# Attention with a mixture of experts: normalisation behind the row maxima, transpositions moved, two batches' query stacks by DMA

## The chip, the cores and the metric

The kernel runs on one core of one Trainium2 chip. The metric is the device time of one execution in microseconds (us).

## The reference

Four batches of 256 rows x (width 128) are normalised and attend over 512 context rows, with 16 heads of width 8. An output product and a residual follow, then a second layer normalisation and a feed-forward part of eight gated experts (the two best of eight, by rank) and one shared expert.

```python
energy = jnp.einsum('nqhd,nkhd->nhqk', q, k)
energy = jnp.where(mask == 0, jnp.float32(-1e+20), energy)
attn = jax.nn.softmax(energy / np.float32(np.sqrt(D)), axis=3)
out = jnp.einsum('nhqk,nkhd->nqhd', attn, v).reshape(N, Lq, H * D)
return out @ W_out.T + b_out
...
x = x + _L0_xattn_ref(ctx_1024, ctx_1024, _layernorm(x, axis=-1), mask_Bx1xSxS2_ik1, L0_xattn_W_out, L0_xattn_b_out)
x = x + _L0_ffn_ref(_layernorm(x, axis=-1), L0_ffn_gate_w, L0_ffn_gate_bias, L0_ffn_w1, L0_ffn_w2, L0_ffn_w3, L0_ffn_sw1, L0_ffn_sw2, L0_ffn_sw3)
```

The softmax is the exact one, with its row maximum.

## The kernel before

Every engine has its own written-out program in `build`, and semaphores tie them. The attention is done in 16 steps (`STEPS`): step n is batch b = n // 4 with head group g = n % 4 of four heads. A step has four tiles u = 0 to 3 (`KT`).

**Scores are computed twice.** The max scores (`max_scores`, L1162) have queries in the rows; VectorE adds the mask and takes the row maximum (`row_max`, L859), 128 x 512 at a time, two (c = 0, 1) per tile. They run `LOOK` = 7 tiles ahead of the tile that TensorE works on for the second scores (`scores`, L1203), which have the keys in the rows, get the mask by a product with the identity (`masked`, L1217), and go to ScalarE for the exponential (L528). Query and key are stacked from three bf16 parts each (24 bits in all), and the row maximum enters as three more rows of the query stack. For this GpSimd splits the maxima of step n + 1 in three parts (`shift_parts`, L695 to L701) into `q_wide`, TensorE transposes them (`shift`, L1112, at u = 1 of step n), and ScalarE copies them into `q_st` (L465).

**Values.** The product of step n - 1 with the values (`values`, L1232) is done in step n behind tiles 0 and 1. It writes PSUM bank `PVB`. ScalarE copies the result (L472), TensorE transposes it ahead of tile 3 (L1241), and VectorE's `normalize` (reciprocal L868, product L872 into `o_nat`) reads the transposed half of the bank. The next `values` wait for it:

```python
if tiles[0] == 0:
    pe.wait_ge(v_placed, CG * (n + 1))
    if n:
        pe.wait_ge(on_ok, n)
```

`normalize` stands in step n at u = 3 (`TURN_AT`), between the two row maxima of that tile.

**Misc operations.** `misc_ops(n, u, place)` lists small TensorE operations behind a tile: place a is ahead of a values product, b behind it. They are: the shift transposes; `turn`, the transposition of the query stack of half a batch (eight 128 x 128 blocks, L1104; ScalarE copies it, L458); `oT`, the transposes of the attention output (L1116); `wout`, the output product (L1122); `xT`, the transposes of the second normalisation's rows (L1126); `gate`, the gate product (L1132). Max scores and misc operations share three PSUM banks in turn (`RING`); each waits until the third one before it has been read, through `taken(earlier[...])`. So the max product behind a misc operation waits for later maxima than one behind another max product.

**Query stacks.** GpSimd normalises the next batch's rows, casts the high parts (`q_high`) at g = 0, and makes the lower parts (`q_low`, L660 to L665) at g = 1, behind `shift_parts(n + 1)`. Then heads 0 to 7 are transposed by TensorE (`turn` at g = 1, u = 3), heads 8 to 15 by two DMA transposes on SP's queue (`turn_q`, L362). The first max product of the next batch is in tile u = 1 of g = 2. At the end of a step GpSimd makes the low part of an expert's weights in some steps (`w_low`, L726); VectorE turns masks into numbers at (2, 0), (6, 0), (10, 0) (L842) and at (1, 0), (3, 0), (7, 0).

The expert part behind the attention is TensorE's products in three parts (L1247), up to the end.

Of the kernel before, what the change touches and what calls it, by code (L numbers as in the profile page):

```python
# [29 lines left out]
P = 128  # L30
B, SQ, D, SK = 4, 256, 128, 512
HEADS, DH = 16, 8
GH = 4
GROUPS = HEADS // GH
STEPS = B * GROUPS
KT = SK // P
QT = SQ // P
# [19 lines left out]
CG = 2  # L57
PAIRS = HEADS // CG
# [16 lines left out]
LOOK = 7  # L75
TILES = KT * STEPS
# [34 lines left out]
def build(nc, x, ctxT, ctx, mask, maskT, wo, bo, gateT, gbias, ffn, cst, idb, outT, comb):  # L111
    with ExitStack() as st:
# [6 lines left out]
        def sems(name, n=2):  # L119
            return [sem(f"{name}{i}") for i in range(n)]  # L120
# [108 lines left out]
        k_preset, kw_preset, qw_preset, qw_blank = sems("k_preset", B), sem("kw_preset"), sem("qw_preset"), sem("qw_blank")  # L229
        v_placed, v_zero, mask0_ok, mask_ok = sem("v_placed"), sem("v_zero"), sem("mask0_ok"), sem("mask_ok")  # L230
        mt_ok, ms_in = sem("mt_ok"), sem("ms_in")
        q_turned = sems("q_turned", B)
        kp_chain, kp_ok = sem("kp_chain"), sem("kp_ok")
        kw_high, kw_low, kw_turned, k0_ok, k0_half = (
            sem("kw_high"), sem("kw_low"), sem("kw_turned"), sem("k0_ok"), sem("k0_half"))
# [34 lines left out]
        def misc_ops(n, u, place):  # L270
            b, g = divmod(n, GROUPS)
            at = (g, u, place)
            ops = []
            if (u, place) == (1 if n else 2, "b") and n + 1 < STEPS:
                ops.append(("shift", n + 1))
            if b + 1 < B:
                ops += {(1, 3, "b"): [("turn", 2 * b + 2)]}.get(at, [])
            if b:
                ops += {(1, 0, "a"): [("oT", b - 1)], (1, 1, "a"): [("wout", b - 1)], (2, 0, "b"): [("xT", b - 1)],
                        (2, 3, "a"): [("gate", b - 1)]}.get(at, [])  # L280
            if (n, u, place) == CWT0:
                ops.append(("cwT", 0))
            return ops
# [7 lines left out]
        TURN_AT = 3  # L291
# [33 lines left out]
        def _(sp):  # L325
# [32 lines left out]
            def turn_q(b):  # L358

                sp.wait_ge(qp_ok, b)  # L360
                for t in range(QT):
                    sp.dma_start(q_st[b][:, PAIRS // 2:, P * t:P * (t + 1)],  # L362
                                 q_wide[b % 2][:, t, HEADS // 2:].rearrange("p h w -> p (h w)"), transpose=True
                                 ).then_inc(q_turned[b], 16)

            swap_halves(0)
            stack_k(1)
# [236 lines left out]
        def _(pool):  # L604
# [49 lines left out]
            def q_low(b):  # L654

                src, part = q_source(b)
                pool.wait_ge(qp_chain, 6 * b - 5)
                if b == 1:
                    pool.wait_ge(qw_low, 5)
                G.tensor_tensor(q_rest[:], src, part[0][0], ALU.subtract).then_inc(qp_chain, 1)  # L660
                pool.wait_ge(qp_chain, 6 * b - 2)
                for dst in part[1]:
                    G.tensor_copy(dst, q_rest[:]).then_inc(qp_chain, 1)
                pool.wait_ge(qp_chain, 6 * b)
                G.tensor_tensor(part[2][0], q_rest[:], part[1][0], ALU.subtract).then_inc(qp_ok, 1)  # L665
# [73 lines left out]
            for n in range(STEPS):  # L739
# [3 lines left out]
                if g == 0:  # L743
                    if b + 1 < B:
                        if b == 0:
                            pool.wait_ge(x_in, 16)
                        deviation(0, b + 1)
                        center(0, b + 1)
                        q_high(b + 1)
                    if n == 0:  # L750
                        for k in range(1, GROUPS):
                            place_v(k)
                    elif n + GROUPS - 1 < STEPS:
                        place_v(n + GROUPS - 1)
                if g == 1:
                    if b + 1 < B:
                        q_low(b + 1)
                    if b:
                        deviation(1, b - 1)
                        center(1, b - 1)  # L760
                    else:
                        G.memset(k_st[2][:].bitcast(U32), MINUS_ONES).then_inc(k_preset[2], 1)
# [40 lines left out]
        def _(dve):  # L803
# [177 lines left out]
            for n in range(STEPS):  # L981
                b, g = divmod(n, GROUPS)
                for u in range(KT):
                    for c in range(CG):
                        if KT * n + u + LOOK < TILES:
                            row_max(*divmod(KT * n + u + LOOK, KT), [c])
                        if (u, c) == (TURN_AT, 0) and n:
                            normalize(n - 1)
                    for op in misc_ops(n, u, "a"):
                        misc_use(*op)  # L990
                    for op in misc_ops(n, u, "b"):
# [83 lines left out]
        def _(pe):  # L1075
# [6 lines left out]
            def taken(op):  # L1082

                if op:
                    what, i = op
                    pe.wait_ge(READ[what], i // 2 + 2 if what == "turn" and i > 1 else i + 1)
                    if op == ("xT", B - 1):
                        pe.wait_ge(xl_ok, B)

# [49 lines left out]
            def max_scores(n, w, groups=range(CG)):  # L1139
# [3 lines left out]
                if w == 0 and groups[0] == 0:  # L1143
                    if b == 0:
                        pe.wait_ge(k0_ok, g + 1)
                        if g < 2:
                            pe.wait_ge((k0_half, q0_half)[g], 1)
                    elif g == 0:
                        pe.wait_ge(k_stacked[b], 16 * CG * SLOTS)
                    if b and g == GROUPS // 2:  # L1150
                        pe.wait_ge(q_turned[b], 16 * QT)
                    elif g % 2 == 0:
                        pe.wait_ge(q_ok, b + g // 2 + 1 + (b > 0))
                for c in groups:
                    r = CG * tile + c
                    if tile >= LOOK:
# [275 lines left out]
```

## Time and profile before

| | |
|---|---|
| median of 3 runs | 215.56 us (215.4 to 215.74) |
| the profiled execution's own time | 215.52 us |
| its span in the trace | 213.7 us |
| busy: TensorE, VectorE, ScalarE, GpSimd | 197.5, 164.4, 143.7, 131.0 us |
| max scores on TensorE (L1162) | 256 x 391 ns |
| row maxima on VectorE (L859) | 128 x 686 ns |
| granted TensorE clock | full over the whole span |
| DMA packets, bytes | 18122, 19.70 MB |

In the traces PE is TensorE, PEld its weight loads, DVE VectorE, ACT ScalarE, POOL GpSimd, SP the engine that only issues DMAs (SPq is its queue). Matmuls overlap, so the start of one group to the start of the next tells what it costs, not the sum of its durations. The idle time before an instruction stands in brackets with what ended it. The busy share is an average; what holds an engine at one place is read from the timeline.

### The profile page before, as it was taken

The numbers are of one execution on the slowest core, as the hardware profiler recorded it, in microseconds if no ns is written. First come the engines' busy times: TensorE is split into PE (matmuls) and PEld (weight loads), VectorE is DVE, ScalarE is ACT, GpSimd is POOL, SyncE is SP. The second block draws the span as 40 slices with busy tenths as digits, with TensorE's granted clock in tenths as the row PEclk, the third lists the DMA queues.
The fourth block names the chain that finished last, engine by engine and source line by source line (L and its number), as shares of the span: only waits on it lengthen the run. The fifth ranks groups of instructions, "written<-read, shape, count | busy, mean of one in ns | idle before, by whom it ended". The sixth has DMA issues, their size and how long they took to land.

```text
span 213.7 us, 5559 instructions
## 1 busy us (share of the span) xinstructions
PE 197.5 (92%) x2142; PEld 125.2 (59%) x2142; DVE 164.4 (77%) x420; ACT 143.7 (67%) x178; POOL 131.0 (61%) x219
## 2 busy tenths in 40 slices
PE   1899899999999999999999999999989999999992
PEld 1564444454545544455454545787778888888871
DVE  5999988989898898987889801589976658767673
ACT  4673778978788777887888868567545544655541
POOL 6067997789897968936416700685705756577640
PEclk9999999999999999999999999999999999999999
DMA  5745999535057320240000005220004511322003
GB/s 173 250 99 96 283 326 214 168 83 175 3 88 235 100 77 3 49 127 6 0 3 3 0 6 148 76 74 25 2 3 149 173 51 54 131 70 67 0 0 98
DMA packets 18122, 19.70 MB, mean 92 GB/s; under 512 B 4720, under 2 KB 12720, under 8 KB 18096
## 3 DMA queue, kind: packets, MB, share of 16 engines
q1 hardware_dynamic: 17488, 18.95, 31.6%
q10 hardware_dynamic: 608, 0.39, 0.7%
q8 instruction: 17, 0.28, 0.5%
q14 instruction: 9, 0.07, 0.1%
HBM read 14.59 MB, written 0.56 MB: 71 GB/s over the span
## 4 chain that ended last, share of the span: by engine, by line
PE 58%; DVE 26%; issue 5%; POOL 4%; ACT 4%; DMA 2%; POOLq 0%; DVEq 0%; ACTq 0%
PE ps L1247 28%; DVE junk L859 15%; PE ps L1232 11%; PE ps L1162 5%; PE ps L1203 3%; PE ps L1217 3%; PE ps L1112 2%; DMA vN<-in_ctx 2%; DVE g_p L1024 1%; DVE o_nat L872 1%; PE ps L1122 1%; DVE prob L1019 1%; DVE k_st L1024 1%; POOL xhat L626 1%; PE ps L1116 1%
## 5 line engine op out<-in xcount | busy, mean ns | idle before, releaser
L859 DVE CUSTOM_DVE_ANT_0 junk<-ps,mask_b 128x512 bf16<-128x512 f32 x128 | 81.7, 686 | 11.1 <-PE ps L1162 10.9
L528 ACT ACTIVATE prob<-ps 128x1024 f32<-128x1024 f32 x64 | 65.4, 1025 | 18.6 <-PE ps L1217 16.5
L791 POOL TENSOR_TENSOR prob<-prob 128x512 f32<-128x512 f32 x32 | 43.6, 1382 | 38.9 <-ACT prob L546 29.5
L1162 PE MATMUL ps<-k_st,q_st 51*64 51x512 bf16 x256 | 41.5, 391 | 4.2 <-DVE rmax L859 3.0
L1247 PE MATMUL ps<-xn_p,w_p 128*128 128x512 f32 x168 | 42.9, 399 | 0.0
L1203 PE MATMUL ps<-q_st,k_st 51*64 51x256 bf16 x512 | 40.9, 277 | 0.0
L1247 PEld LDWEIGHTS ps<-xn_p,w_p 128*128 128x128 f32 x168 | 30.8, 188 | 6.9 <-issue 0.4
L1232 PE MATMUL ps<-prob,v_st 128*32 128x256 f32 x512 | 34.1, 385 | 0.2 <-ACT prob L528 0.2
L546 ACT ACTIVATE prob<-ps 128x1024 f32<-128x1024 f32 x17 | 17.5, 1029 | 17.2 <-PE ps L1247 15.3
L1162 PEld LDWEIGHTS ps<-k_st,q_st 51*64 51x64 bf16 x256 | 13.6, 104 | 22.5 <-issue 10.9
L1217 PE MATMUL ps<-mask_t,identb 64*64 64x512 bf16 x128 | 24.8, 377 | 0.0
L1217 PE MATMUL ps<-mask_s,identb 64*64 64x512 bf16 x128 | 24.6, 377 | 0.0
L1232 PEld LDWEIGHTS ps<-prob,v_st 128*32 128x32 f32 x512 | 13.5, 109 | 14.5 <-issue 7.3
L695 POOL CAST q_wide<-rmax 128x8 bf16<-128x8 f32 x16 | 5.6, 352 | 18.6 <-DVE rmax L859 18.6
L1203 PEld LDWEIGHTS ps<-q_st,k_st 51*64 51x64 bf16 x512 | 15.9, 105 | 1.7 <-issue 1.3
L1019 DVE TENSOR_TENSOR ps<-prob,ps 128x1024 f32<-128x1024 f32 x11 | 13.5, 1228 | 2.9 <-POOL prob L791 2.4
L1272 PE MATMUL ps<-identb 128*128 128x256 bf16 x48 | 8.8, 323 | 4.5 <-DMA identb<-in_idb 4.5
L1217 PEld LDWEIGHTS ps<-mask_s,identb 64*64 64x64 bf16 x128 | 12.5, 106 | 0.0
L1217 PEld LDWEIGHTS ps<-mask_t,identb 64*64 64x64 bf16 x128 | 12.2, 106 | 0.0
L1247 PE MATMUL ps<-xn_p,k_st 128*128 128x512 f32 x48 | 12.1, 395 | 0.0
L1247 PE MATMUL ps<-k_st,w_p 128*128 128x512 f32 x42 | 11.2, 402 | 0.8 <-DVE k_st L1024 0.8
L1024 DVE TENSOR_TENSOR k_st<-ps,k_st 128x1024 fp32r<-128x1024 f32 x5 | 6.1, 1225 | 7.1 <-ACT k_st L553 7.1
(139 smaller groups left out, 330.6 us busy)
## 6 DMA issues: line engine op xcount, KB each, us to landing
prob<-comb_dram SPq DMA_DIRECT2D x16, 256.0 KB, 3.3
w_raw<-in_ffn SPq DMA_DIRECT2D x9, 384.0 KB, 3.5
k_st<-k_part SPq DMA_DIRECT2D x36, 64.0 KB
mask_i<-in_mask SPq DMA_DIRECT2D x4, 512.0 KB, 5.3
mask_ti<-in_maskT SPq DMA_DIRECT2D x4, 512.0 KB, 6.1
mask_s<-mask_t SPq DMA_DIRECT2D x8, 128.0 KB, 3.1
vN<-in_ctx SPq DMA_DIRECT2D x1, 768.0 KB, 8.4
kT<-in_ctxT SPq DMA_DIRECT2D x1, 512.0 KB, 8.7
```

The lines of the kernel that those rows point to most:

```text
L528: nc.scalar.activation(prob[n % 2][:, u].rearrange("p j q -> p (j q)"), ps[:, bank:bank + 2, :].rearrange("p a q -> p (a q)"), ACT.Exp, sc ...
L546: nc.scalar.activation(sil[v % 2], ps[:, H1(v):H1(v) + MT, :].rearrange("p m t -> p (m t)"), ACT.Silu).then_inc(sil_ok, 1)
L791: G.tensor_tensor(own, own, cb[k % 3], ALU.mult).then_inc(scaled_ok, 1)
L859: V.tensor_tensor_reduce(out=junk[:, (CG * tile + c) % 3, :], in0=ps[:, max_bank(n, w, c), :], in1=mask_b[:, QT * b + t, :], scale=1.0, sc ...
L1019: V.tensor_tensor(product(v), sil[v % 2], ps[:, bank:bank + MT, :].rearrange("p m t -> p (m t)"), ALU.mult).then_inc(gat_ok, 1)
L1024: V.tensor_tensor(g_p[v % 2][1].rearrange("p m t -> p (m t)"), product(v), g_p[v % 2][0].bitcast(F32).rearrange("p m t -> p (m t)"), ALU.s ...
L1162: ins = T.matmul(ps[half:half + RG, max_bank(n, w, c), :], rows(q_st, b, c)[:, 2 * g + i, P * t + half:P * t + half + RG], rows(k_st, b, c ...
L1203: T.matmul(ps[half:half + RG, 2 * (u % 2) + c, SQ * i:SQ * (i + 1)], rows(k_st, b, c)[:, 2 * g + i, P * u + half:P * u + half + RG], rows( ...
L1217: ins = T.matmul(ps[half:half + RG, 2 * (u % 2) + c, :].rearrange("p (i q) -> p i q", i=2), identb[RG * c:RG * (c + 1), 0, RG * c:RG * (c ...
L1232: ins = T.matmul(ps[32 * j:32 * j + 32, PVB, 0:SQ], v_st[:, n % GROUPS, u, j, :], prob[n % 2][:, u, j, :], start=(u == 0), stop=(u == KT - 1),
L1247: ins = T.matmul(ps[:, bank, :], lhs[a], rhs[b], start=start and k == 0, stop=stop and k == 2, skip_group_check=True)
L1272: T.matmul(ps[:, PVB, 0:2 * P], identb[:, 0, :], identb[:].rearrange("p a b -> p (a b)"), start=True, stop=True)
```

## The change

- `normalize(n - 1)` stands behind both row maxima of u = 3, no longer between them.
- `oT` goes from place a to place b of (g = 1, u = 0): behind the values product. `xT` goes from (2, 0, b) to (2, 1, b): behind the values product and the shift transposes of the next tile.
- For batches 2 and 3 heads 0 to 7 too are transposed by DMA; `turn` is left for batches 0 and 1. The first max products of these batches wait for the DMA.
- The subtraction that starts the lower parts goes to the end of the g = 0 step, ahead of `shift_parts(n + 1)` of the g = 1 step; the rest (`q_lower`) stays.

```diff
+        q_turned = sems("q_turned", 2 * B)
...
-            if b + 1 < B:
-                ops += {(1, 3, "b"): [("turn", 2 * b + 2)]}.get(at, [])
+            if b == 0:
+                ops += {(1, 3, "b"): [("turn", 2)]}.get(at, [])
             if b:
-                ops += {(1, 0, "a"): [("oT", b - 1)], (1, 1, "a"): [("wout", b - 1)], (2, 0, "b"): [("xT", b - 1)],
+                ops += {(1, 0, "b"): [("oT", b - 1)], (1, 1, "a"): [("wout", b - 1)], (2, 1, "b"): [("xT", b - 1)],
                         (2, 3, "a"): [("gate", b - 1)]}.get(at, [])
...
                 sp.wait_ge(qp_ok, b)
-                for t in range(QT):
-                    sp.dma_start(q_st[b][:, PAIRS // 2:, P * t:P * (t + 1)],
-                                 q_wide[b % 2][:, t, HEADS // 2:].rearrange("p h w -> p (h w)"), transpose=True
-                                 ).then_inc(q_turned[b], 16)
+                for half in range(2):
+                    for t in range(QT):
+                        if b > 1 or half:
+                            sp.dma_start(q_st[b][:, PAIRS // 2 * half:PAIRS // 2 * (half + 1), P * t:P * (t + 1)],
+                                         q_wide[b % 2][:, t, HEADS // 2 * half:HEADS // 2 * (half + 1)]
+                                         .rearrange("p h w -> p (h w)"), transpose=True).then_inc(q_turned[2 * b + half], 16)
...
                 G.tensor_tensor(q_rest[:], src, part[0][0], ALU.subtract).then_inc(qp_chain, 1)
+
+            def q_lower(b):
+
+                src, part = q_source(b)
                 pool.wait_ge(qp_chain, 6 * b - 2)
...
                     elif n + GROUPS - 1 < STEPS:
                         place_v(n + GROUPS - 1)
+                    if b + 1 < B:
+                        q_low(b + 1)
                 if g == 1:
                     if b + 1 < B:
-                        q_low(b + 1)
+                        q_lower(b + 1)
...
-                    for c in range(CG):
-                        if KT * n + u + LOOK < TILES:
-                            row_max(*divmod(KT * n + u + LOOK, KT), [c])
-                        if (u, c) == (TURN_AT, 0) and n:
-                            normalize(n - 1)
+                    if KT * n + u + LOOK < TILES:
+                        row_max(*divmod(KT * n + u + LOOK, KT))
+                    if u == TURN_AT and n:
+                        normalize(n - 1)
...
-                    if b and g == GROUPS // 2:
-                        pe.wait_ge(q_turned[b], 16 * QT)
+                    if g == 0 and b > 1 or g == GROUPS // 2 and b:
+                        pe.wait_ge(q_turned[2 * b + g // 2], 16 * QT)
```

The order on the engines, at three places. VectorE in step 1, tile 3, before and then after; each pair ISA is one row maximum (`junk` is its scrap output, `rmax` the maximum):

```order
L859 ISA junk,rmax<-ps,mask_b 128x512 [waits max_scored]
L859 ISA rmax 128x1
L868 RECIPROCAL rsum<-ps 128x8 [waits pvt_ok]
L872 TENSOR_TENSOR o_nat<-ps,rsum 128x2x32 [waits rsum_ok]
L859 ISA junk,rmax<-ps,mask_b 128x512 [waits max_scored]
L859 ISA rmax 128x1
```

```order
L867 ISA junk,rmax<-ps,mask_b 128x512 [waits max_scored]
L867 ISA rmax 128x1
L867 ISA junk,rmax<-ps,mask_b 128x512 [waits max_scored]
L867 ISA rmax 128x1
L876 RECIPROCAL rsum<-ps 128x8 [waits pvt_ok]
L880 TENSOR_TENSOR o_nat<-ps,rsum 128x2x32 [waits rsum_ok]
```

The normalisation has moved behind the second maximum, in all steps from 1 to 14 in which there are maxima.

GpSimd from the end of step 0 to step 1, before and then after (`s_rest` and `rmax` belong to the split of the shifts, `q_rest` to the lower parts):

```order
L712 COPY v_st<-vN 128x4x2x8 x6
L695 CAST q_wide<-rmax 128x2x4 [waits shift_ok,max_taken]
L697 TENSOR_TENSOR s_rest<-rmax,q_wide 128x8 [waits sp_chain]
L699 CAST q_wide<-s_rest 128x2x4 [waits sp_chain]
L701 TENSOR_TENSOR q_wide<-s_rest,q_wide 128x2x4 [waits sp_chain]
L660 TENSOR_TENSOR q_rest<-xhat,q_wide 128x256 [waits qw_low,qp_chain]
L663 CAST q_wide<-q_rest 128x32x8 [waits qp_chain]
```

```order
L718 COPY v_st<-vN 128x4x2x8 x6
L662 TENSOR_TENSOR q_rest<-xhat,q_wide 128x256 [waits qw_low,qp_chain]
L701 CAST q_wide<-rmax 128x2x4 [waits shift_ok,max_taken]
L703 TENSOR_TENSOR s_rest<-rmax,q_wide 128x8 [waits sp_chain]
L705 CAST q_wide<-s_rest 128x2x4 [waits sp_chain]
L707 TENSOR_TENSOR q_wide<-s_rest,q_wide 128x2x4 [waits sp_chain]
L669 CAST q_wide<-q_rest 128x32x8 [waits qp_chain]
```

The subtraction has moved ahead of the four operations of the split.

TensorE in step 6, from the values product behind tile 1 to the second max product of tile 2, before and then after (`xhat` is read by xT):

```order
L1232 MATMUL ps<-prob,v_st 32x256 [waits exp_ok]
L1232 MATMUL ps<-prob,v_st 32x256 x7
L1112 MATMUL ps<-identb,q_wide 128x128 [waits sp_ok,xn2_ok]
L1112 MATMUL ps<-identb,q_wide 128x128 x3
L1162 MATMUL ps<-k_st,q_st 64x512 [waits max_taken,exp_ok]
L1162 MATMUL ps<-k_st,q_st 64x512
L1203 MATMUL ps<-q_st,k_st 64x256 x4
L1162 MATMUL ps<-k_st,q_st 64x512 [waits max_taken]
```

```order
L1239 MATMUL ps<-prob,v_st 32x256 [waits exp_ok]
L1239 MATMUL ps<-prob,v_st 32x256 x7
L1119 MATMUL ps<-identb,q_wide 128x128 [waits sp_ok,max_taken]
L1119 MATMUL ps<-identb,q_wide 128x128 x3
L1133 MATMUL ps<-cs,xhat 128x128 [waits norm_ok1,max_taken]
L1133 MATMUL ps<-cs,xhat 128x128
L1169 MATMUL ps<-k_st,q_st 64x512 [waits max_taken,exp_ok]
L1169 MATMUL ps<-k_st,q_st 64x512
L1210 MATMUL ps<-q_st,k_st 64x256 x4
L1169 MATMUL ps<-k_st,q_st 64x512 [waits shift_ok]
```

xT now follows the shift transposes, and the second max product waits for ScalarE's copy of the shifts (`shift_ok`).

## Rows read from the trace of the kernel before

**Rows 1.** Of the page: busy time of the engines; the chain that ended last, by engine.

```profile
PE 197.5 (92%) x2142; PEld 125.2 (59%) x2142; DVE 164.4 (77%) x420; ACT 143.7 (67%) x178; POOL 131.0 (61%) x219
...
PE 58%; DVE 26%; issue 5%; POOL 4%; ACT 4%; DMA 2%; POOLq 0%; DVEq 0%; ACTq 0%
```

**Rows 2.** Timeline of TensorE, step 7 to 8: start us, us, instruction, [idle before].

```profile
73.66 0.40 PE L1162 MATMUL ps<-k_st,q_st 51*64 51x512 bf16 x2
...
74.62 1.07 PE L1232 MATMUL ps<-prob,v_st 128*32 128x256 f32 x16
...
77.54 0.38 PE L1112 MATMUL ps<-identb,q_wide 128*128 128x128 bf16 x4
```

**Rows 3.** Timeline of VectorE, the same stretch.

```profile
73.31 0.69 DVE L859 CUSTOM_DVE_ANT_0 junk<-ps,mask_b 128x512 bf16<-128x512 f32 x1
...
73.93 0.20 DVE L868 RECIPROCAL rsum<-ps 128x8 f32<-128x8 f32 x1
74.16 0.23 DVE L872 TENSOR_TENSOR o_nat<-ps,rsum 128x64 f32<-128x64 f32 x1
```

**Rows 4.** Timeline of TensorE, step 6 to 7 (gate).

```profile
67.97 0.40 PE L1162 MATMUL ps<-k_st,q_st 51*64 51x512 bf16 x2 [0.48 <-DVE rmax L859]
```

**Rows 5.** Timeline of TensorE, step 5 to 6 (row transposition of batch 2).

```profile
59.05 0.62 PE L1104 MATMUL ps<-identb,q_wide 128*128 128x128 bf16 x8
...
60.53 0.40 PE L1162 MATMUL ps<-k_st,q_st 51*64 51x512 bf16 x2 [0.48 <-DVE rmax L859]
...
61.09 1.07 PE L1232 MATMUL ps<-prob,v_st 128*32 128x256 f32 x16
62.09 0.44 PE L1126 MATMUL ps<-cs,xhat 128*128 128x128 f32 x2
...
64.24 0.40 PE L1112 MATMUL ps<-identb,q_wide 128*128 128x128 bf16 x4
```

**Rows 6.** Timeline of TensorE, step 8 to 9 (output transposes).

```profile
81.26 0.44 PE L1116 MATMUL ps<-cs,o_nat 128*128 128x128 f32 x2 [0.35 <-DVE rmax L859]
81.63 1.07 PE L1232 MATMUL ps<-prob,v_st 128*32 128x256 f32 x16
```

**Rows 7.** Timeline of GpSimd in step 1: split of the shifts, subtraction.

```profile
28.13 0.22 POOL L695 CAST q_wide<-rmax 128x8 bf16<-128x8 f32 x1
...
29.00 0.23 POOL L701 TENSOR_TENSOR q_wide<-s_rest,q_wide 128x8 bf16<-128x8 f32 x1
29.17 0.72 POOL L660 TENSOR_TENSOR q_rest<-xhat,q_wide 128x256 f32<-128x256 f32 x1
```

**Rows 8.** Timeline of TensorE: shift transposes of steps 1, 3 and 14.

```profile
29.39 0.38 PE L1112 MATMUL ps<-identb,q_wide 128*128 128x128 bf16 x4 [0.27 <-POOL q_wide L701]
...
43.07 0.38 PE L1112 MATMUL ps<-identb,q_wide 128*128 128x128 bf16 x4 [0.47 <-POOL q_wide L701]
...
119.73 0.38 PE L1112 MATMUL ps<-identb,q_wide 128*128 128x128 bf16 x4
```

**Rows 9.** Timeline of GpSimd, step 5 to 6: weights' low part, split of the shifts.

```profile
60.46 1.82 POOL L726 TENSOR_TENSOR w_p<-w_raw,w_p 128x768 fp32r<-128x768 f32 x1
62.23 0.68 POOL L695 CAST q_wide<-rmax 128x8 bf16<-128x8 f32 x1
...
63.56 0.24 POOL L701 TENSOR_TENSOR q_wide<-s_rest,q_wide 128x8 bf16<-128x8 f32 x1
```

**Rows 10.** Timeline of VectorE, step 6: the turned mask.

```profile
61.61 1.21 DVE L842 TENSOR_SCALAR mask_t<-mask_ti 128x1024 bf16<-128x1024 int32 x1
```

**Rows 11.** SP's queue; issue of the transposes; landing of batch 2's, and of all six.

```profile
57.83 3.16 SPq L362 DMA_TRANSPOSE q_st<-q_wide  x2
...
L362 SPq DMA_TRANSPOSE q_st<-q_wide x6: 1222/1260/1895, 31.7 to 87.3; - x6
...
DMA to landing us min/median/max: 3.2/3.4/3.7
...
DMA to landing us min/median/max: 2.4/3.4/4.8
```

More of the change, by code:

```diff
@@ L231, in build @@
         mt_ok, ms_in = sem("mt_ok"), sem("ms_in")
-        q_turned = sems("q_turned", B)
+        q_turned = sems("q_turned", 2 * B)
         kp_chain, kp_ok = sem("kp_chain"), sem("kp_ok")
@@ L1085, in taken @@
                     what, i = op
-                    pe.wait_ge(READ[what], i // 2 + 2 if what == "turn" and i > 1 else i + 1)
+                    pe.wait_ge(READ[what], i + 1)
                     if op == ("xT", B - 1):
@@ L1149, in max_scores @@
                         pe.wait_ge(k_stacked[b], 16 * CG * SLOTS)
-                    if b and g == GROUPS // 2:
-                        pe.wait_ge(q_turned[b], 16 * QT)
+                    if g == 0 and b > 1 or g == GROUPS // 2 and b:
+                        pe.wait_ge(q_turned[2 * b + g // 2], 16 * QT)
                     elif g % 2 == 0:
-                        pe.wait_ge(q_ok, b + g // 2 + 1 + (b > 0))
+                        pe.wait_ge(q_ok, 2 * b + g // 2 + 1)
                 for c in groups:
```

## The prediction

> **What bounds the kernel now.** I read the page first: TensorE is busy for 92% of the span, VectorE for 77% [rows 1]. In the chain that ended last VectorE still has 26% and GpSimd 4% [rows 1]. So TensorE is not alone; in the attention part (18 to 128 us) it is held, here and there, by a row maximum or by a split of the shifts. Then I read the timelines of TensorE, VectorE and GpSimd side by side, step by step. Step n has tiles u = 0 to 3; its shift transposes (L1112, for step n + 1) come at u = 1.
>
> A **plain** transition, step 7 to 8 [rows 2, 3]: the tile (8,0) begins at 73.66, the values product L1232 at 74.62, the shift transposes at 77.54. VectorE starts the first maximum of u = 3 at 73.31, the reciprocal at 73.93, and the product o_nat ends at 74.16 + 0.23 = 74.39. A maximum takes 0.61 to 0.62 from start to start (73.31 to 73.93). The values product waits for o_nat (the semaphore on_ok), so it has 0.23 us to spare today.
>
> A **gate** transition, 6 to 7 [rows 4]: a misc operation stands between u = 3 and the next tile. The ring of three PSUM banks then makes the second max product wait for the second maximum of u = 3, which stands behind the normalisation: 0.48 us of wait. The **turn** transition 5 to 6 has the same wait and eight transposes besides [rows 5]. In an **oT** transition (8 to 9) the output transposes wait 0.35 for that maximum [rows 6].
>
> **The change, part by part.** I follow the start of the tile behind the shift transposes, before against after.
>
> *Step 1, subtraction ahead of the split.* GpSimd's split ends at 29.00 + 0.23 = 29.23, the subtraction follows at 29.17 and takes 0.72, and TensorE's shift transposes had waited 0.27 for that split and began at 29.39 [rows 7, 8]. The split does not wait for a maximum here, so it comes 0.7 later: +0.70. The row transposition that stays in step 1 gives back 0.35, because its second max product no longer waits behind the normalisation (the like wait in [rows 5] is 0.48, here it is a little less). Net **+0.35**. In steps 5 and 9 the subtraction falls into a gap in which GpSimd waits for the maxima, and brings the end of the low parts forward, at no cost.
>
> *Normalisation behind both maxima, plain transitions.* The second maximum now runs from 73.93 to 74.54; o_nat ends 0.61 later than before, at 75.00, and the values product begins at 75.06 for 74.62: a new stall of 0.44. Cover: the shift transposes come 2.92 behind the values product in [rows 2], but 64.24 - 61.09 - 0.37 = 2.78 where nothing holds them [rows 5] (0.37 for one pair of fp32 transposes: 81.26 to 81.63 in [rows 6]). So 0.14 of the stall is hidden by the split of GpSimd, and 0.30 is left. Steps 3, 7 and 11 are such: **+0.90**. In step 2 it costs nothing, as the next shift transposes (43.07) waited 0.47 for GpSimd [rows 8], and that work hangs on maxima that do not come later. Bounds of one stall: 0 where the shift waits by more than 0.44, and 0.50 where nothing is hidden and the semaphore is slow.
>
> *Output transposes behind the values.* The wait of 0.35 goes, but the values then wait for o_nat: the second maximum is ready 0.38 earlier (reciprocal and product), the normalisation adds 0.46, so they start at about 81.3 for 81.63, and the transposes add their 0.37 behind them. Next tile 82.64 for 82.63: **0** for steps 4, 8 and 12.
>
> *Gate transitions (6 and 10).* The second maximum comes 0.38 earlier, and o_nat is still ready before the values. But the moved row transposition xT now sits next to the shift transposes in the ring, so the second max product of u = 2 waits for ScalarE's copy of the shifts, by my estimate 0.15, mostly hidden by VectorE's run of maxima. I take -0.30 each: **-0.60**. Bounds -0.38 and -0.20.
>
> *Query stacks of batches 2 and 3 (transitions 5 and 9).* Eight transposes (0.62 [rows 5]) and the wait of 0.48 go, about 1.0 with the overlap; the plain stall of 0.44 comes. Values at 60.54 for 61.09, and since xT (62.09) is no longer ahead, TensorE reaches the shift transposes at 63.32 for 64.24. There it meets GpSimd: the low part of the weights runs 60.46 to 62.28, mask_t starts at 61.61 and lasts 1.21, the cast at 62.23 lasts 0.68 where the one at 28.13 lasts 0.22, and the split ends at 63.80 [rows 7, 9, 10]. With the weights' part about 0.3 earlier (the subtraction of 0.72 is out of the way, but statistics that GpSimd needs next do not come earlier) mask_t ends near 62.5, the split at 63.5, the shift transposes start at 63.6; xT comes behind them and the next tile starts at 64.31 for 64.57. So of 1.0 us saved only 0.26 is kept, twice: **-0.52**. Price of the cover: if GpSimd were free 0.3 earlier, it would be -0.56 each; if it gains nothing, +0.07.
>
> The stretched cast is VectorE and GpSimd holding each other up: 0.68 against 0.22, over when mask_t is over [rows 9, 10]. The Trainium skill (SBUF — State Buffer, "Who interferes with whom") says that a two-port VectorE operation and a GpSimd operation lock the shared port pair against each other for the whole instruction, and that the issue order decides who blocks. By that rule the absorption above holds as long as mask_t starts ahead of the cast, and the trace agrees.
>
> *The transposes by DMA.* For batch 2 they are issued when the low parts are done, 57.8 [rows 11]. The second lands 3.2 after its issue, which is 1.26 after the first (the median of an issue): 57.8 + 1.3 + 3.2 = 62.3. The first product that needs them is in tile (6,1), by the above at 61.5, plus what the terms ahead added (about 0.65): 62.2. That is no reserve at all, but 0.2 of delay is hidden under GpSimd's split. For batch 3 the landing takes less (2.4, the shortest [rows 11]). I cost it at 0; bounds 0 and, with the longest landing of 4.8, 57.8 + 1.3 + 4.8 = 63.9, a delay of 1.7, of which 1.4 shows. Two more issues on SP's queue (2.6 us) push load_w, the mask halves and the key stack back; they are needed a step or more later. ScalarE loses two copies that nothing waited for afterwards.
>
> *Step 14.* The plain stall is hidden by the split of GpSimd (119.73 [rows 8]) and by xT gone from ahead, but xT's 0.37 now stands behind a transposition that waits anyway: **+0.37**.
>
> Sum: 0.35 + 0.90 + 0 - 0.60 - 0.52 + 0.37 = **+0.50**. Behind 128 us TensorE runs the expert part as before and carries it to the end. The profiled execution took 215.52 (span 213.7); plus 0.50 is 216.0. The median of the runs shown is 215.56, so the two stand level.
>
> **Rivals.** (1) *No stall that counts, faster.* If the values product can slip by 0.44 without moving the shift transposes in steps 3, 7 and 11 as well, because GpSimd's split is later there than I think, 0.90 goes and -0.40 remains: 215.1. For it: step 2 is of that kind. Against: in [rows 2] the cover is 0.14. If the start term is smaller too, 214.8. (2) *The transposes come late, slower.* Tile (6,1) and tile (10,1) wait for the DMA; 1.4 in batch 2 and, with the longer landing, as much in batch 3: 216.0 + 1.4 to 2.8, some 217.4 to 218.8. It decides from a landing above 3.4 on in batch 2 and above about 3.5 in batch 3. For it: landings up to 4.8 [rows 11] and four in a row instead of two. Against: the two of the half that is needed first are also issued first, so what follows them in the queue comes too late to hold them. (3) *The terms cancel.* Each is a few tenths; GpSimd may free itself earlier in 5 and 9 (-0.56 each), or the gates bring 0.38: then 215.4 to 215.8, which no one can tell from no change.
>
> A rule speaks for the second rival: the Trainium skill (VectorE: DVE Perf Modes, "Rules for kernel authors") prefers TensorE for a 128x128 transpose where PSUM will do, and gives 1309 ns for one by DMA. By it eight such blocks of a first half, one after another, would take 10.5 us, an estimate from that page, and the tile would wait some 6 us. The trace disagrees: four blocks land 3.2 us after their issue [rows 11].
>
> **How the numbers follow.** A difference of 0.2%, 0.43 us, is about what a measurement of this kernel can tell from none. Forecast 45%, first rival 22%, second 10%, third 20%, others 3%. The forecast's own spread (215.8 to 216.4) puts most of it above 215.99. Faster by over 0.2%: 0.23; within: 0.27; slower: 0.50. The range runs from 214.9 (rival 1) to 217.2 (a late transpose in one batch), and leaves out the worst of rival 2.
>
> **What would show it.** The values product in steps 3, 7 and 11 would start at once behind o_nat, 1.4 behind the tile's start for 0.96. The shift transposes of step 1 would start at 30.1. The wait of 0.48 would be gone in the gate transitions. In steps 6 and 10 the shift transposes would wait for GpSimd's split, with xT behind them. No product would wait for q_st longer than 0.2. If the shift transposes in steps 4, 8 and 12 start no later behind the tile of the step before than now, the main term is wrong.

## The result and the profile after

| | before | after |
|---|---|---|
| median | 215.48 us (4 runs, 215.34 to 215.74) | 218.13 us (4 runs, 217.65 to 219.1) |
| the profiled execution: time, span | 215.52, 213.7 us | 217.96, 216.2 us |

The ratio is 1.012, with a 95% interval of 1.0097 to 1.0143: slower by 2.6 us. I had predicted slower by 0.5, and the result lies above the upper end of my range (217.2).

The page after, busy time and the chain that ended last (compare [rows 1]), and its costliest wait of TensorE: line, releaser, us in total, times, longest.

```profile
PE 196.2 (91%) x2126; PEld 124.7 (58%) x2126; DVE 162.5 (75%) x420; ACT 141.6 (66%) x176; POOL 131.5 (61%) x219
...
PE 54%; DVE 22%; POOL 8%; issue 6%; ACT 5%; DMA 4%; SPq 1%; POOLq 0%; DVEq 0%; ACTq 0%
...
PE ps L1239 <- DVE o_nat L880: 4.5, 10, 0.5
```

TensorE is busy for 1.3 us less and the span is 2.5 longer, so the loss is waiting and not work. GpSimd has grown from 4% to 8% of the chain and the DMA from 2% to 4%. Ten values products wait for `o_nat`, 0.45 each; before, none did.

A plain transition after, 7 to 8. TensorE first, then VectorE (compare [rows 2, 3]).

```profile
74.71 0.40 PE L1169 MATMUL ps<-k_st,q_st 51*64 51x512 bf16 x2
...
76.19 1.07 PE L1239 MATMUL ps<-prob,v_st 128*32 128x256 f32 x16 [0.45 <-DVE o_nat L880]
...
78.97 0.40 PE L1119 MATMUL ps<-identb,q_wide 128*128 128x128 bf16 x4
```

```profile
74.97 0.69 DVE L867 CUSTOM_DVE_ANT_0 junk<-ps,mask_b 128x512 bf16<-128x512 f32 x1
...
75.58 0.20 DVE L876 RECIPROCAL rsum<-ps 128x8 f32<-128x8 f32 x1
75.82 0.23 DVE L880 TENSOR_TENSOR o_nat<-ps,rsum 128x64 f32<-128x64 f32 x1
```

The VectorE line shown first is the second maximum, and the normalisation stands behind it. The values product begins 1.48 behind the tile's start, for 0.96 before, and the shift transposes come 4.26 behind it for 3.88: 0.38 lost, with nothing waiting for the split. `o_nat` ends at 75.82 + 0.23 = 76.05 and the product begins 0.14 later.

Step 1: the shift transposes (compare the first of [rows 8]).

```profile
30.45 0.38 PE L1119 MATMUL ps<-identb,q_wide 128*128 128x128 bf16 x4 [0.94 <-POOL q_wide L707]
```

The turn of batch 2, transition 5 to 6: TensorE (compare [rows 5]).

```profile
61.81 1.07 PE L1239 MATMUL ps<-prob,v_st 128*32 128x256 f32 x16 [0.45 <-DVE o_nat L880]
...
63.43 0.40 PE L1169 MATMUL ps<-k_st,q_st 51*64 51x512 bf16 x2 [0.55 <-DMA q_st<-q_wide]
...
65.21 0.40 PE L1119 MATMUL ps<-identb,q_wide 128*128 128x128 bf16 x4
65.44 0.39 PE L1133 MATMUL ps<-cs,xhat 128*128 128x128 f32 x2
65.77 0.40 PE L1169 MATMUL ps<-k_st,q_st 51*64 51x512 bf16 x2
66.28 0.40 PE L1169 MATMUL ps<-k_st,q_st 51*64 51x512 bf16 x2
...
67.99 0.61 PE L1139 MATMUL ps<-gate_sb,xn 128*128 128x8 f32 x4
```

The same stretch on SP's queue, GpSimd and VectorE, and the landing of the transposes issued there (compare [rows 9 to 11]).

```profile
58.12 5.84 SPq L364 DMA_TRANSPOSE q_st<-q_wide  x4
```

```profile
61.36 1.82 POOL L732 TENSOR_TENSOR w_p<-w_raw,w_p 128x768 fp32r<-128x768 f32 x1
63.13 0.67 POOL L701 CAST q_wide<-rmax 128x8 bf16<-128x8 f32 x1
...
64.46 0.24 POOL L707 TENSOR_TENSOR q_wide<-s_rest,q_wide 128x8 bf16<-128x8 f32 x1
```

```profile
62.80 0.92 DVE L850 TENSOR_SCALAR mask_t<-mask_ti 128x1024 bf16<-128x1024 int32 x1
```

```profile
DMA to landing us min/median/max: 2.4/3.1/3.8
```

Tile (6,1) was ready at 63.43 - 0.55 = 62.88 and waited for the DMA. The split ended at 64.46 + 0.24 = 64.70, before TensorE came to its shift transposes at 65.21. So here the DMA was the last to be ready, not GpSimd.

The output transposes, step 8 to 9 (compare [rows 6]).

```profile
82.81 1.07 PE L1239 MATMUL ps<-prob,v_st 128*32 128x256 f32 x16 [0.45 <-DVE o_nat L880]
83.81 0.44 PE L1123 MATMUL ps<-cs,o_nat 128*128 128x128 f32 x2
84.17 0.40 PE L1169 MATMUL ps<-k_st,q_st 51*64 51x512 bf16 x2
```

One wait has taken the place of another: 0.35 for a maximum before, 0.45 for `o_nat` now.

Step 14: TensorE, then ScalarE.

```profile
118.67 1.07 PE L1239 MATMUL ps<-prob,v_st 128*32 128x256 f32 x16 [0.45 <-DVE o_nat L880]
...
121.27 0.38 PE L1119 MATMUL ps<-identb,q_wide 128*128 128x128 bf16 x4
122.33 0.44 PE L1133 MATMUL ps<-cs,xhat 128*128 128x128 f32 x2 [0.68 <-ACT q_st L467]
...
124.20 0.61 PE L1139 MATMUL ps<-gate_sb,xn 128*128 128x8 f32 x4
```

```profile
121.37 0.37 ACT L474 COPY pv_sb<-ps 128x256 f32<-128x256 f32 x1
121.69 0.59 ACT L467 COPY q_st<-ps 128x512 bf16<-128x512 bf16 x1
```

xT waits 0.68 until ScalarE has copied the shifts, and ScalarE does the copy of the values' result first. The line of the kernel that gives out the banks says why they wait for each other; `own` are the tile's max products:

```python
settle(op, RING[places % len(RING)] if own else MISC)
```

As long as a tile has max products, neighbours in the order get different banks of the three. From tile u = 1 of step 14 on there are none, and every misc operation gets `MISC`: xT's bank is the one that the shift transposes have just filled.

**The account.** I follow the start of TensorE's shift transposes (of the tile behind them where xT stands between), after against before. The first of them, at 17.48, is 0.40 later already. This is the first loads and the first products, and it goes from 0 to 1.2 in kernels that are alike up to there (last section), so I leave it out.

| where | predicted | measured |
|---|---|---|
| step 1 | +0.35 | +0.30 |
| plain, steps 3, 7, 11 | 3 x 0.30 | 0.38, 0.37, 0.39: +1.14 |
| oT, steps 4, 8, 12 | 0 | 3 x 0.11: +0.33 |
| gates, 6 and 10 | -0.60 | -0.14, -0.15: -0.29 |
| turns, 5 and 9 | -0.52 | +0.01, -0.36: -0.35 |
| step 14 | +0.37 | +1.12 |
| sum | +0.50 | +2.25 |

The gate product of step 14 starts 2.66 later than before (124.20 for 121.54), and 2.66 - 0.40 is 2.26. The end of the span is 2.5 later.

### The profile page after: what moved, and what is told of

Same layout as the page of the kernel before. It is cut to its first block, busy times and chain, and to the rows that moved or that the text cites. A ratio compares the mean times of both kernels' runs of the same rounds, so it can differ in the third digit from the quotient of the medians.

```text
span 216.2 us, 5527 instructions
## 1 busy us (share of the span) xinstructions
PE 196.2 (91%) x2126; PEld 124.7 (58%) x2126; DVE 162.5 (75%) x420; ACT 141.6 (66%) x176; POOL 131.5 (61%) x219
## 4 chain that ended last, share of the span: by engine, by line
PE 54%; DVE 22%; POOL 8%; issue 6%; ACT 5%; DMA 4%; SPq 1%; POOLq 0%; DVEq 0%; ACTq 0%
PE ps L1254 28%; DVE junk L867 13%; PE ps L1239 11%; PE ps L1169 5%; PE ps L1210 2%; PE ps L1224 2%; DMA vN<-in_ctx 2%; DMA q_st<-q_wide 2%; PE ps L1119 2%; POOL xhat L628 2%; DVE g_p L1031 1%; DVE prob L1026 1%; DVE k_st L1031 1%; DVE o_nat L880 1%; POOL w_p L732 1%
## 5 line engine op out<-in xcount | busy, mean ns | idle before, releaser
L799 POOL TENSOR_TENSOR prob<-prob 128x512 f32<-128x512 f32 x32 | 44.6, 1415 | 37.0 <-ACT prob L548 27.3
L1239 PEld LDWEIGHTS ps<-prob,v_st 128*32 128x32 f32 x512 | 14.3, 109 | 19.4 <-ACT prob L530 8.9
L467 ACT COPY q_st<-ps 128x512 bf16<-128x512 bf16 x16 | 9.4, 586 | 3.2 <-PE ps L1119 3.2
```

Source lines behind the costliest of these rows:

```text
L467: nc.scalar.copy(q_st[b][:, 2 * g:2 * g + 2, :].rearrange("p r q -> p (r q)"), ps[:, home["shift", n], 0:SQ].bitcast(BF16)).then_inc(shift ...
L799: G.tensor_tensor(own, own, cb[k % 3], ALU.mult).then_inc(scaled_ok, 1)
L1239: ins = T.matmul(ps[32 * j:32 * j + 32, PVB, 0:SQ], v_st[:, n % GROUPS, u, j, :], prob[n % 2][:, u, j, :], start=(u == 0), stop=(u == KT - 1),
```

## Experiments

### Each part alone, on the kernel before

Four kernels on one chip, with 30 runs of the kernel before among them (median 215.69).

**e1_norm**: normalisation behind both maxima, nothing else.

```diff
-                    for c in range(CG):
-                        if KT * n + u + LOOK < TILES:
-                            row_max(*divmod(KT * n + u + LOOK, KT), [c])
-                        if (u, c) == (TURN_AT, 0) and n:
-                            normalize(n - 1)
+                    if KT * n + u + LOOK < TILES:
+                        row_max(*divmod(KT * n + u + LOOK, KT))
+                    if u == TURN_AT and n:
+                        normalize(n - 1)
```

> The kernel before with one part of the change: the normalisation behind both maxima. Theory A (the loss is made of waits in the attention, and the main one is the values product waiting for o_nat, 0.51 in each plain transition): steps 2, 3, 7, 11, 13 get that wait, the shift transposes behind them come 0.4 later (step 2: 0), but the waits behind a misc operation go (0.35 in step 1, 0.38 each in steps 5, 6, 9, 10) and the three output transitions gain 0.2 each; sum -0.7, 214.8. Theory B (the loss comes from the transposes by DMA): no loss from this part, so also at or under 215.5; the two differ in what the part gives in the other kernels.

Measured: 215.55, ratio 0.9987 (0.9975 to 0.9999). Hardly anything, where I had expected 0.7 faster. In the trace the shift transposes gain 0.37 in step 1, and 0.37 or 0.38 in each turn and gate; they lose 0.38 to 0.40 in each plain step, 0.07 to 0.09 in each oT step and 0.34 between steps 13 and 14. Gains and losses cancel. The oT steps, for which I had expected a gain of 0.2 each, are where the expectation was most off.

**e2_moves**: oT and xT moved, nothing else.

```diff
-                ops += {(1, 0, "a"): [("oT", b - 1)], (1, 1, "a"): [("wout", b - 1)], (2, 0, "b"): [("xT", b - 1)],
+                ops += {(1, 0, "b"): [("oT", b - 1)], (1, 1, "a"): [("wout", b - 1)], (2, 1, "b"): [("xT", b - 1)],
```

> The kernel before with oT and xT moved and nothing else. Theory A: with the normalisation still between the maxima o_nat is early, so the values product does not wait, and each of the three output transitions gains 0.4 (-1.3); xT behind the shift transposes costs 0.1 to 0.3 in steps 6 and 10, and about 1.0 in step 14, where it shares its bank with the shift transposes and waits for ScalarE's copy (0.68). Sum about +0.2, 215.7. Theory B: no effect, 215.5.

Measured: 216.93 (7 runs), ratio 1.004 (1.0023 to 1.0057), which is 0.9 us slower where I had expected 0.2. This pair holds a gain and two losses. In the trace oT gains 0.36 at each of its three places. xT's move loses 1.05 in step 14, and 0.50 and 0.48 in batches 2 and 3, from the shift transposes of step 5 to those of step 7 and from 9 to 11, where I had expected 0.1 to 0.3. TensorE in step 6:

```profile
64.99 0.38 PE L1112 MATMUL ps<-identb,q_wide 128*128 128x128 bf16 x4 [0.36 <-POOL q_wide L701]
```

With xT gone from ahead, the shift transposes wait for GpSimd's split, which xT had covered before, and its 0.37 comes behind them in the open. h2 below, with oT moved and xT not, is level over the same stretch (14.54 for 14.51).

**e3_dma**: batches 2 and 3 wholly by DMA (the parts of the diff on `turn` and `q_turned`), nothing else.

> The kernel before with batches 2 and 3's query stacks wholly by DMA and nothing else. Theory A: tile (6,1) waits for the second transpose, which lands near 62.9 where the tile began at 62.46: +0.4; batch 3 lands in time and gains 0.3; sum about +0.1, 215.6. Theory B: most of the measured +2.6 is here, 217.5 or more.

Measured: 215.77, ratio 0.9999 (0.9986 to 1.0013). Nothing, as I had taken it, but not because the transposes come in time. Tile (6,1) waits 1.3 us for them, the longest wait for a DMA in the attention part. Batch 2 loses 0.39 and batch 3 gains 0.34. Of the 1.3, the part that the eight transposes and GpSimd's split had cost anyway does not show.

**e4_sub**: the subtraction ahead of the split, in all batches.

> The kernel before with the subtraction ahead of the split of the shifts and nothing else. Theory A: the shift transposes of step 1 come 0.7 later and nothing gives it back: +0.6, 216.1. Theory B: 215.5.

Measured: 216.45, ratio 1.0034 (1.0017 to 1.0052). GpSimd and TensorE in step 1 of this kernel:

```profile
28.33 0.73 POOL L660 TENSOR_TENSOR q_rest<-xhat,q_wide 128x256 f32<-128x256 f32 x1
29.00 0.21 POOL L699 CAST q_wide<-rmax 128x8 bf16<-128x8 f32 x1
...
29.87 0.23 POOL L705 TENSOR_TENSOR q_wide<-s_rest,q_wide 128x8 bf16<-128x8 f32 x1
```

```profile
30.25 0.38 PE L1118 MATMUL ps<-identb,q_wide 128*128 128x128 bf16 x4 [0.93 <-POOL q_wide L705]
```

The split ends at 30.10 for 29.23 before (0.20 of it from the start of the run), and TensorE waits 0.93 for 0.27: 0.66 lost in step 1, and nothing in steps 5 and 9.

The four ratios alone add up to -0.0013 + 0.0040 - 0.0001 + 0.0034 = +0.0060, half of the +0.0120 of the whole change. The other half comes from how the parts act on each other.

### The change with one part taken back

On another chip, as g1 below; the kernel before has a median of 215.47 in 13 runs there.

**f1_xt3_back**: the changed kernel, the last batch's xT behind tile 0 again.

```diff
-(2, 1, "b"): [("xT", b - 1)]
+(2, 1 if b < B - 1 else 0, "b"): [("xT", b - 1)]
```

> The changed kernel with only the last xT (step 14) put back behind tile 0's values product. Theory A: the wait of 0.68 for ScalarE's copy and most of the 0.37 behind the shift transposes go; the stall of the values product in step 14 then shows with 0.35. Net -0.8 against the changed kernel, +1.8 against the kernel before. Theory B (it is the number of operations next to each other, not the shared bank): no gain over 0.4.

Measured: 216.98, ratio 1.0079 (1.0059 to 1.0098). Against the 1.012 of the whole change that gives back 0.0041, or 0.9 us. TensorE in step 14:

```profile
119.69 1.07 PE L1239 MATMUL ps<-prob,v_st 128*32 128x256 f32 x16 [0.45 <-DVE o_nat L880]
120.69 0.44 PE L1133 MATMUL ps<-cs,xhat 128*128 128x128 f32 x2
...
122.63 0.40 PE L1119 MATMUL ps<-identb,q_wide 128*128 128x128 bf16 x4
```

The wait of 0.68 is gone. What stays is the stall behind `o_nat`: the shift transposes of step 14 come 0.34 later behind those of step 13 than before, while in the changed kernel they come only 0.01 later.

**f2_norm_back**: the changed kernel, with the normalisation between the maxima again.

> The changed kernel with the normalisation put back between the two maxima. Theory A (the parts don't add: alone the normalisation's place costs nothing, but it takes from the moved oT its gain of 0.36 in each of three steps): +1.6 against the kernel before, so 0.7 or more under the changed kernel. Theory B (the parts add up): putting back a part that alone gives -0.13 makes the kernel slower than the changed one by 0.1.

Measured: 216.14, ratio 1.0044 (1.0026 to 1.0062): 0.0076, or 1.6 us, given back, by an edit that alone is worth 0.3. In batch 2 the tile then waits longer for the DMA instead of for `o_nat`:

```profile
60.62 1.07 PE L1240 MATMUL ps<-prob,v_st 128*32 128x256 f32 x16
62.65 0.40 PE L1170 MATMUL ps<-k_st,q_st 51*64 51x512 bf16 x2 [0.96 <-DMA q_st<-q_wide]
```

**f3_no_dma**: the changed kernel, with the first halves of batches 2 and 3 transposed by TensorE again.

> The changed kernel with the first half of batches 2 and 3's query stacks transposed by TensorE again. Theory A: the DMA is worth nothing either way (batch 2's tile waits 0.55 for it, batch 3's gains what GpSimd's split then takes): within 0.3 of the changed kernel, +2.2 against before. Theory B (a late DMA is what costs): 0.5 or more faster than the changed kernel.

Measured: 217.25, ratio 1.0084 (1.0071 to 1.0097). So in the company of the others the DMA costs 0.0036, or 0.8 us by the ratios. The two traces (after against f3) show 0.4 of it, from the shift transposes of step 5 to those of step 6. The other 0.4 stands in them at the start: the first shift transposes come at 17.88 for 17.48, where the kernels are alike. The rest of the attention part is level. So what these traces show for the DMA is 0.4.

### Why oT and the normalisation do not add up

The kernel before has a median of 215.53 in the 16 runs beside these.

**h2_ot**: the kernel before with oT moved, `(1, 0, "a"): [("oT", b - 1)]` to `(1, 0, "b")`, and nothing else.

> The kernel before with only oT moved behind the values product. Theory A: -0.36 in each of three output transitions, -1.1, 214.4. Theory B (oT's place is worth nothing, the gain in the run with both moves came from xT): 215.5.

Measured: 214.27 (5 runs), ratio 0.9939 (0.9921 to 0.9957): 1.3 us faster.

**h3_norm_ot**: the same and the normalisation behind both maxima.

> The kernel before with oT moved and the normalisation behind both maxima. Theory A (interaction: oT's gain is lost because the values product ahead of it waits for o_nat): as the normalisation alone, -0.1 to -0.3, 215.3. Theory B (the parts add): -1.3, 214.2.

Measured: 215.47, ratio 0.9994 (0.9985 to 1.0004). If the two parts were independent, -0.0061 and -0.0013 would make 0.9926; 0.0068 is missing, which is 1.5 us. TensorE in step 8 to 9, of h2 and then of h3:

```profile
80.86 1.07 PE L1232 MATMUL ps<-prob,v_st 128*32 128x256 f32 x16
81.86 0.44 PE L1116 MATMUL ps<-cs,o_nat 128*128 128x128 f32 x2
```

```profile
81.35 1.07 PE L1231 MATMUL ps<-prob,v_st 128*32 128x256 f32 x16 [0.45 <-DVE o_nat L872]
82.35 0.44 PE L1115 MATMUL ps<-cs,o_nat 128*128 128x128 f32 x2
```

With the normalisation between the maxima, `o_nat` is ready when the values product comes, and oT behind it waits for nothing: 0.36 gained at each of three places. With it behind, the values product meets the same 0.45 as in a plain step. An oT step takes 0.36 less than before in h2, 0.08 more in e1 and 0.10 more in h3, so 0.38 is missing at each of the three, 1.14 in all; over the whole attention part the traces miss 1.24 of the 1.5. f2 shows it from the other side.

### The last xT alone

**h4_xt3**: the kernel before, xT moved in step 14 and nowhere else, with `(2, int(b == B - 1), "b"): [("xT", b - 1)]`.

> The kernel before with only the last batch's xT (step 14) moved behind the shift transposes. Theory A: 0.37 for its own time, which was hidden, and 0.7 of wait for ScalarE's copy of the shifts in the bank that both use: +1.1, 216.6. Theory B: its own time alone, +0.4, 215.9.

Measured: 216.58, ratio 1.0056 (1.0034 to 1.0078): 1.2 us slower by an edit at one place. TensorE:

```profile
120.76 0.38 PE L1112 MATMUL ps<-identb,q_wide 128*128 128x128 bf16 x4 [0.46 <-POOL q_wide L701]
121.82 0.44 PE L1126 MATMUL ps<-cs,xhat 128*128 128x128 f32 x2 [0.68 <-ACT q_st L465]
```

Taking xT from ahead brings the shift transposes no earlier: they wait 0.46 for the split, in which xT's 0.37 had been hidden. Behind them it costs 0.37 and the wait of 0.68, together 1.05. The gate product comes 1.1 later than before, counted from the same shift transposes. With e2 this leaves no batch in which xT's new place pays.

### The parts where they pay

**g1_mix**: oT moved; the normalisation behind the maxima only in steps 1, 5, 6, 9 and 10; the subtraction early only for batches 2 and 3; xT and the transposition by TensorE as before.

```diff
-                        if (u, c) == (TURN_AT, 0) and n:
+                        if (u, c) == (TURN_AT, int(n in (1, 5, 6, 9, 10))) and n:
...
-                ops += {(1, 0, "a"): [("oT", b - 1)]
+                ops += {(1, 0, "b"): [("oT", b - 1)]
...
+                    if b and b + 1 < B:
+                        q_low(b + 1)
                 if g == 1:
                     if b + 1 < B:
-                        q_low(b + 1)
+                        if not (b and b + 1 < B):
+                            q_low(b + 1)
+                        q_lower(b + 1)
```

> The kernel before, with the normalisation behind both maxima only in steps 1, 5, 6, 9, 10 (where a misc operation follows tile 3), oT behind the values product, the subtraction early for batches 2 and 3 only, xT and the transposes as before. Theory A: -0.35 (step 1), -0.37 each in the two turn and the two gate transitions, -0.36 in each of three output transitions: -2.9, 212.7. Theory B (VectorE or GpSimd takes the gains back within the next steps): under -1.5, 214.2 or more.

Measured: 212.36 (4 runs, 212.24 to 212.83), ratio 0.986 (0.9847 to 0.9874), 3.1 us faster than the kernel before. Its chain that ended last, in which TensorE now has 63%, and TensorE in the turn of batch 2:

```profile
PE 63%; DVE 19%; POOL 6%; issue 5%; ACT 4%; DMA 2%; POOLq 0%; DVEq 0%; ACTq 0%
```

```profile
58.93 0.40 PE L1170 MATMUL ps<-k_st,q_st 51*64 51x512 bf16 x2
59.45 0.40 PE L1170 MATMUL ps<-k_st,q_st 51*64 51x512 bf16 x2
60.01 1.07 PE L1240 MATMUL ps<-prob,v_st 128*32 128x256 f32 x16
61.01 0.44 PE L1134 MATMUL ps<-cs,xhat 128*128 128x128 f32 x2
```

The second max product comes 0.52 behind the first, where the kernel before had a wait of 0.48 [rows 5], and the values product waits for nothing. TensorE never waits for `o_nat`. The sum from the traces, oT -0.36 x 3, turns and gates -0.37 x 4 and step 1 -0.35, is -2.9. TensorE's gate product of step 14 comes 3.0 earlier.

**h1_mix_dma3**: g1 with batch 3 wholly by DMA, and the normalisation between the maxima in step 9.

> The mixed kernel (212.4) with batch 3's query stack wholly by DMA, and the normalisation between the maxima in step 9. Theory A: batch 3's transposes land in time (2.5 after issue), TensorE saves eight transposes and a wait, of which GpSimd's split of the shifts leaves 0.3 more than the mixed kernel has: -0.3, 212.1. Theory B (a DMA of a first half always makes tile 1 of the next step wait): slower than the mixed kernel by 0.4 or more.

Measured: 212.23 (5 runs, 211.88 to 213.15), ratio 0.9864 (0.9839 to 0.9889). The times do not tell it from g1. In the trace the shift transposes at the turn of batch 3 stand 2.56 earlier than in the kernel before, for 2.19 in g1, so 0.3 to 0.4 may be there. It is not settled.

## Why the prediction was wrong

Slower was the right direction, and the mechanisms that I named do appear. The sum was too small by 1.75 us, and every term but that of step 1 was off: all five came out slower than I had put them. The remaining 0.40 between the two traces is the start of the run, which the change does not touch.

- **Step 14**, +0.37 predicted, +1.12 measured. This is the largest miss, and the step that failed is that only xT's 0.37 stands behind the shift transposes. The first half of the term held: the stall hides where xT is gone from ahead, and the shift transposes come 0.01 later behind those of step 13 than before (f1, with xT back, shows the stall with 0.34). What I missed altogether is the wait of 0.68 for ScalarE's copy. I had seen that xT next to the shift transposes makes someone wait for that copy in the gate steps, with three banks in turn. I did not ask who shares a bank when the max products have ended. h4 shows it alone: 1.1.
- **Plain steps**, 3 x 0.30 predicted, 1.14 measured. The mechanism held to the row (the values 1.48 behind the tile, for the 1.4 that I had named). The stall was 0.52, not 0.44, since TensorE began 0.14 after the end of `o_nat` where I had added 0.06. Of it 0.14 is hidden, as I took it: 0.52 - 0.38.
- **oT**, 0 predicted, 3 x 0.11 measured. It is the same 0.08 of the semaphore, and a little more. The larger point is what 0 hid: h2 gains 0.36 at each of these places, and the normalisation's new place takes it away. I had costed the two edits together and right in kind, but never wrote down that one cancels the other.
- **Gates**, -0.60 predicted, -0.29 measured. The wait of 0.48 went as predicted, and from the gate product to the next shift transposes it is 0.44 shorter (67.99 to 72.37, for 66.49 to 71.31). But the stretch ahead of the gate product is 0.30 longer. Behind xT the second max product of u = 2 comes 0.51 after the first (65.77 to 66.28), for 0.24 before: 0.27 that I had put at 0.15, mostly hidden. None of it is hidden.
- **Turns**, -0.52 predicted, -0.35 measured, in two halves of different kind. In batch 3 the split of GpSimd ended the wait, as predicted (0.19 at the shift transposes), and -0.36 came for -0.26. In batch 2 I had the transposes landing at 62.3 for a need at 62.2 and wrote that 0.2 is hidden. They were issued 0.3 later (58.12), the second landed 3.8 after its issue for the 3.2 that I took from the row before, so at about 58.12 + 1.22 + 3.8 = 63.1, and the tile waited 0.55. Two signs that I had named failed with it: a product did wait for `q_st` longer than 0.2, and in step 6 the shift transposes did not wait for GpSimd.
- **Step 1**, +0.35 predicted, +0.30 measured. e4 gives +0.66 for the subtraction and e1 -0.37 for the rest, for my +0.70 and -0.35.

Rival 1, no stall that counts, fell: every plain step lost more than forecast. Rival 2 held in part: a tile did wait for the DMA, but by 0.55, not 1.4, and in batch 2 alone. By itself the DMA made no difference (e3); with the other parts it cost 0.4 in the traces (f3). Rival 3, the terms cancel, is what e1 and e3 do alone, and not the whole.

The stretched cast came again: mask_t from 62.80 for 0.92, the cast from 63.13 for 0.67, where one with no mask beside it takes 0.21 (e4, at 29.00). In both kernels mask_t ends 0.54 behind the end of GpSimd's weights operation (62.82 for 62.28, and 63.72 for 63.18) and the cast 0.08 to 0.09 behind mask_t, so it looks as if that operation holds mask_t and mask_t the cast; no run takes one of them away. The Trainium skill (SBUF — State Buffer, "Who interferes with whom") says that of a two-port VectorE operation and a GpSimd operation the one that issues first has the shared ports for the whole instruction, and the trace agrees. It cost nothing here, as TensorE came later still.

On the transposes by DMA, the Trainium skill (VectorE: DVE Perf Modes, "The three transpose paths") gives 1309 ns for one 128x128 block. Taken four times that would be 5.2 us, an estimate from that page, and the trace does not agree with adding them up: four blocks land in 2.4 to 3.8 us. The advice of the Trainium skill (VectorE: DVE Perf Modes, "Rules for kernel authors"), to use TensorE for a 128x128 transpose where PSUM will do, fits batch 2, where the tile waited for the landing: f3 is faster than the whole change.

The range was too narrow because its upper end allowed for one late transfer alone. Five terms were mis-sized by 0.17 to 0.75, all in the same direction, and I had treated such errors as if they would partly cancel. Batch 2's transposes I had put at the cheap end of their bounds (0, of 0 to 1.4), the gates came out beyond theirs, and oT and step 14, which missed by 1.08 together, had no bounds at all.

## What to carry to other kernels

An edit that moves work behind something pays only where what it was ahead of is what somebody waits for. The same line gained 0.37 in turn and gate steps and lost 0.38 in plain ones, so it is worth a condition by step. With that condition, oT in its new place, the subtraction early for batches 2 and 3 alone, and xT and the transposition by TensorE left as they were, the kernel takes 212.4 us for 218.1. When an operation moves next to another one, ask at each place of the order who owns the bank before it, above all at the edges of a loop, where the neighbours that usually stand between have run out. And when two edits act on the same wait, cost them as one: alone they were worth 0.3 and 1.3 us, together 0.1.

## What was not expected of the hardware

The start of a run differs by about 1 us in kernels that are alike there. In e1, e2, f1 and h4 TensorE's clock is granted at half (0.50, the level of 1.2 GHz) for some 3 us at 11 to 14 us. Windows of the kernel before, then of e1: stretch, its length, busy us and instructions by engine, granted clock, share of DMA, GB/s.

```profile
8.00:10.00 2.00, 1.69 (x17) 1.24 (x16) 1.96 (x7) 0.69 (x2) 0.00 (x0) 1.00 0.83 272
...
12.00:14.00 2.00, 2.00 (x28) 1.23 (x26) 2.00 (x7) 1.92 (x3) 1.85 (x3) 1.00 0.68 161
```

```profile
8.00:10.00 2.00, 1.21 (x16) 0.92 (x16) 1.97 (x7) 0.68 (x2) 0.00 (x0) 1.00 0.71 225
...
12.00:14.00 2.00, 2.00 (x18) 1.14 (x18) 1.81 (x6) 1.47 (x2) 1.85 (x3) 0.50 0.66 156
```

From 8 to 10 us TensorE was busy for 1.21 in e1 and for 1.69 in the kernel before (from 10 to 12 for 1.37 in both, with e1's clock at 0.77 by then), and from 12 to 14 it does 18 instructions for 28. The shift transposes of the first step come 1.0 later, and that never comes back. The runs of h1 show the size by themselves: 213.15 and 213.07 at a mean clock of 0.992, 211.88 and 212.11 at 1.0. It also moves medians of few runs: 219.1 of the changed kernel (0.989), two of e2's seven runs and four of e4's twelve (0.992) are such, and without them the medians are 217.96, 216.49 and 216.24. No run here shows what makes TensorE less busy in that start; e1's edit acts only later.

Two DMA transposes of the same shape, issued one after the other, landed 2.4 and 3.8 us after their issue in batch 2, and those of batch 3 all in 2.5 or 2.6. Batch 2 is the later one in every kernel that does all four by DMA: there the first half is complete 5.1 (after), 4.8 (e3), 5.4 (f1) and 4.4 us (f2) behind the first issue, and in batch 3 their median landing is 2.5 us. What sets batch 2 apart is open. A landing time that is to be counted on within half a microsecond is not read from one execution.
